# Keeping half of the products in PSUM, giving one rotation to GpSimd, and a new order on TensorE and ScalarE, in a small language-model layer on eight cores

## The chip, the cores and the metric

The kernel runs as one program on the 8 NeuronCores of one Trainium2 chip. Each core takes one sequence of 512 tokens, and the cores do not speak to each other. The metric is the device time in microseconds of the slowest core.

## The reference, cut to what matters

Token embeddings plus a fixed position encoding give h (512 x 256 for each core). Then come an attention-like block and a feed-forward block. The block that this change touches is the first:

```python
k_real = (x @ Wk)                          # x: layernorm of h, 512 x 256; Wk, Wv: 256 x 1024
v = x @ Wv
k = exp(1j * k_real * 10)                  # a phase for each token and channel
rotors = exp(1j * t * freqs)               # a position phase
out_pos   = real(cumsum(v * rotors)            * conj(rotors)) / sqrt(t + 1)
out_assoc = real(cumsum(v * conj(roll(k, 1)))  * k)            / sqrt(t + 1)
out = out_pos * gate0 + out_assoc * gate1
h = h + out @ Wo                           # Wo: 1024 x 256
```

The cumulative sums run over the tokens. The feed-forward block that follows quantises its weights to three values by their mean size, and its activations to 8 bits.

## The kernel before, in words

The 1024 channels are cut into eight tiles of 128 channels, j = 0 to 7. A tile has channels in the partitions and the 512 tokens in the free dimension. Complex numbers are kept as a cosine part and a sine part, so that one tile of products is 128 x 4 x 512: two parts for positions, two for keys.

One tile goes through four engines. The order on each engine is written out by hand, and semaphores tie the engines together.

- **TensorE**: `project_key` and `project_value` (6 matmuls of 512 columns each, because the fp32 operands are split into fp16 halves), `turns` (the position phase in turns), `drop_turns` and `drop_key_turns` (take the whole turns off in PSUM), `project_out` (16 fp32 matmul records of 256 columns, from `rot` into `o_ps`).
- **ScalarE**: for keys and for positions each a rounding (`round_key`, `round_turns`), a conversion (`whole_key_turns`, `whole_turns`) and three table functions (`key_trig`, `rotor_trig`). It also takes the high halves of the weights, by quarters (`take_highs`, 0 to 3).
- **VectorE**: `position_products` and `key_products` multiply v by the phases and the gate (a [128, 1] pointer scalar). `scans` makes the cumulative sum: it adds an even and the next odd token and accumulates the pairs, so a scan has 256 elements; four scans a tile. `fill` adds the even product to get the sums in between. `turn_positions` and `turn_keys` multiply by the phases again, 1024 elements each. `split_quarters` takes the low halves of the weights.
- **GpSimd**: `add_pairs` adds the two position parts to the two key parts, in `rot`.

`keys`, `mem`, `rot` and `prod` have two or three buffers. In PSUM, `uv_ps[j % 2]` holds the key phase and the value of tile j side by side, so that TensorE and ScalarE work one to two tiles ahead of VectorE; `turn_ps[r % 2]` holds position phases.

Around the tiles: `take_highs(1)` stands on ScalarE ahead of the first key's rounding. In tile 7 VectorE makes `w_mean` and `w_scale` (the mean sizes of the feed-forward weights) once all four scans have been issued; ScalarE waits for them, rounds 2 x 2048 columns of weights (line 456) and takes the signs of half of them (line 462), and only then reads `h2` out of `o_ps` (line 471). `project_last` on TensorE adds the last tile from `att[0]` and `att[1]`, which VectorE makes.

## Time and profile before

| | us |
|---|---|
| median of 3 runs | 130.17 (130.1 to 133.25) |
| the profiled execution, whole | 131.74 |
| its span on the slowest core (core 0) | 129.9 |
| spans of the other cores | 126.4 to 128.6 |
| VectorE busy on core 0 | 108.8 (84%) |
| TensorE busy | 101.0 (78%) |
| ScalarE busy | 85.6 (66%) |
| GpSimd busy | 29.9 (23%) |

The profile is one execution on its slowest core. A row of the timeline gives the start, the duration, the engine, the line of the kernel, the operation, what it writes and reads, and how many instructions are merged in it; in brackets stands how long the engine had been idle and who ended that. Durations overlap with the next instruction by some hundredths of a microsecond, so the distance from start to start is what an instruction occupies its engine for. A duration of a merged row runs from the first start to the last end. The 1.8 us by which the profiled time exceeds its span lie outside the instructions.

### The profile page before, as it was taken

To read this page: it belongs to the slowest core of one execution; us is meant where nothing else is said; L and a number is where in the kernel's file an instruction comes from. 1 tells how busy PE (TensorE), PEld (TensorE's weight loads), DVE (VectorE), ACT (ScalarE), POOL (GpSimd) and SP (SyncE) were. 2 spreads that over 40 slices of the span, in tenths; PEclk is the share of its full clock that TensorE was granted. 3 is DMA by queue.
4 is the path that set the end of the run, shared out by engine and by line. 5 is a ranking of instruction groups with operands and counts; after the bars stand their busy time and mean duration, and the time that the engine had idled before them with its cause. 6 is when DMAs were issued, how large, how long until landed. Compare 5 with 4: busy or idle time off the path is not lost.

```text
span 129.9 us, 1511 instructions; the slowest of 8 cores (126.4 to 129.9 us)
## 1 busy us (share of the span) xinstructions
PE 101.0 (78%) x498; PEld 66.6 (51%) x498; DVE 108.8 (84%) x192; ACT 85.6 (66%) x141; POOL 29.9 (23%) x33
## 2 busy tenths in 40 slices
PE   0149398648639999999999939759798997986991
PEld 0029294213113575748384808648497842445680
DVE  1503968999999999999999999999959459999981
ACT  3099025869479379696977989007978758793920
POOL 4670310002402403307034070246205300000000
PEclk9999959996865799999999995999999999999999
DMA  4783889200000007900000000000000000000013
GB/s 95 120 231 127 123 228 366 92 0 8 0 0 0 3 0 229 383 33 0 5 0 0 0 0 0 0 0 0 0 0 0 8 0 0 0 0 0 5 40 121
DMA packets 3223, 7.20 MB, mean 55 GB/s; under 512 B 784, under 2 KB 1552, under 8 KB 2832
## 3 DMA queue, kind: packets, MB, share of 16 engines
q1 hardware_dynamic: 2736, 6.43, 17.4%
q0 software_dynamic: 192, 0.52, 1.5%
q10 hardware_dynamic: 288, 0.16, 0.4%
q8 instruction: 4, 0.07, 0.2%
q14 instruction: 3, 0.02, 0.1%
HBM read 6.59 MB, written 0.52 MB: 55 GB/s over the span
## 4 chain that ended last, share of the span: by engine, by line
DVE 42%; PE 23%; issue 15%; ACT 9%; DMA 8%; POOL 1%; DVEq 0%; POOLq 0%; ACTq 0%
DVE mem L868 11%; PE uv_ps L574 6%; DMA h<-emb,idx 6%; DVE rot L891 6%; DVE prod L853 6%; DVE mem L876 5%; ACT hid L501 2%; PE o_ps L617 2%; DMA idx<-tokens 2%; PE turn_ps L702 2%; DVE rot L885 2%; PE o_ps L740 1%; PE o_ps L560 1%; PE uv_ps L740 1%; PE uv_ps L702 1%
## 5 line engine op out<-in xcount | busy, mean ns | idle before, releaser
L617 PE MATMUL o_ps<-out_w,rot 128*128 128x256 f32 x112 | 27.6, 402 | 4.3 <-POOL rot L318 4.3
L318 POOL TENSOR_TENSOR rot<-rot 128x1024 f32<-128x1024 f32 x7 | 16.5, 2360 | 52.8 <-DVE rot L891 52.8
L617 PEld LDWEIGHTS o_ps<-out_w,rot 128*128 128x128 f32 x112 | 22.0, 201 | 8.7 <-POOL rot L318 4.7
L868 DVE TENSOR_TENSOR_SCAN mem<-prod 128x256 f32<-128x256 f32 x32 | 19.6, 669 | 0.1
L574 PE MATMUL uv_ps<-x_parts,key_w 128*128 128x512 f16 x48 | 14.2, 441 | 0.0
L574 PE MATMUL uv_ps<-x_parts,value_w 128*128 128x512 f16 x42 | 11.9, 428 | 0.0
L553 PE MATMUL uv_ps<-ident 128*128 128x128 f32 x68 | 11.2, 326 | 0.0
L553 PEld LDWEIGHTS uv_ps<-ident 128*128 128x128 f32 x68 | 10.9, 243 | 0.1
L876 DVE TENSOR_TENSOR mem<-mem,prod 128x512 f32<-128x512 f32 x16 | 10.6, 697 | 0.0
L858 DVE SCALAR_TENSOR_TENSOR prod<-uv_ps,smalls,key 128x1024 f32<-128x1024 f32 x8 | 10.2, 1278 | 0.1
L853 DVE SCALAR_TENSOR_TENSOR prod<-uv_ps,smalls,rotor 128x1024 f32<-128x1024 f32 x8 | 10.2, 1280 | 0.0
L885 DVE TENSOR_TENSOR rot<-mem,rotor 128x1024 f32<-128x1024 f32 x8 | 10.0, 1246 | 0.0
L348 ACT ACTIVATE rounded_rotor<-turn_ps 128x512 f32<-128x512 f32 x8 | 4.8, 599 | 7.7 <-PE turn_ps L540 7.7
L891 DVE TENSOR_TENSOR rot<-mem,key 128x1024 f32<-128x1024 f32 x8 | 9.8, 1220 | 0.0
L456 ACT ACTIVATE hid<-hid,round_bias,w_scale 128x2048 f32<-128x2048 f32 x2 | 4.1, 2088 | 7.3 <-DVE w_scale L917 7.3
L574 PEld LDWEIGHTS uv_ps<-x_parts,key_w 128*128 128x128 f16 x48 | 5.2, 108 | 6.5 <-issue 2.5
L574 PEld LDWEIGHTS uv_ps<-x_parts,value_w 128*128 128x128 f16 x42 | 4.5, 110 | 6.6 <-issue 3.0
L540 PE MATMUL turn_ps<-time_bits,freq_pieces 12*128 12x512 bf16 x8 | 2.9, 437 | 6.0 <-DVE freq_pieces L787 6.0
L361 ACT ACTIVATE rotor<-turn_ps 128x512 f32<-128x512 f32 x8 | 4.8, 594 | 4.0 <-PE turn_ps L546 4.0
L606 PE MATMUL uv_ps<-whole_key,minus_turn 128*128 128x512 f16 x8 | 3.3, 412 | 5.0 <-ACT whole_key L377 5.0
L801 DVE TENSOR_TENSOR h<-h,encoding 128x256 f32<-128x256 f32 x4 | 1.6, 418 | 6.1 <-DMA h<-emb,idx 6.1
L546 PE MATMUL turn_ps<-whole_rotor,minus_turn 128*128 128x512 f16 x8 | 3.5, 440 | 4.0 <-ACT whole_rotor L355 4.0
(123 smaller groups left out, 199.9 us busy)
## 6 DMA issues: line engine op xcount, KB each, us to landing
hid<-w_value SPq DMA_DIRECT2D x4, 256.0 KB, 6.6
hid<-w_key SPq DMA_DIRECT2D x4, 256.0 KB, 7.4
out_w<-w_out SPq DMA_DIRECT2D x1, 1024.0 KB, 9.9
hid<-w_up SPq DMA_DIRECT2D x1, 1024.0 KB, 6.6
...
```

The costliest lines, as they stand in the source:

```text
L318: pool.tensor_tensor(r[:, 0:2, :], r[:, 0:2, :], r[:, 2:4, :], ALU.add).then_inc(pair_ready, 1)
L348: act.activation(rounded_rotor[r % 2][:, :], turn_ps[r % 2][:, :], ACT.Copy, bias=ROUND_UNIT).then_inc(turn_rounded, 1)
L361: act.activation(rotor[:, r, 0, :], turn_ps[r % 2][:, :], ACT.Abs).then_inc(turn_abs, 1)
L553: pe.matmul(bank[:, 0:P], ident[:, :], ident[:, :], start=True, stop=True)
L574: mm = pe.matmul(dest, weights[:, w, q, k, cols], x_parts[:, x, k, :], start=n == 0, stop=n == 3 * DT - 1 and not more, skip_group_check=more)
L617: return pe.matmul(o_ps[:, i, :], part[:, tokens_of_tile], out_w[:, j, :], start=start, stop=stop, skip_group_check=True)
L853: dve.scalar_tensor_tensor(prod[j % 2][:, 0:2, :], v_twice(j), gate[:, j, 0:1], rotor[:, j, :, :], ALU.mult, ALU.mult).then_inc(prod_ready, 1)
L858: dve.scalar_tensor_tensor(prod[j % 2][:, 2:4, :], v_twice(j), gate[:, j, 1:2], key[j % KEYS][:, :, 0:T], ALU.mult, ALU.mult).then_inc(pro ...
L868: r = dve.tensor_tensor_scan(m[:, s, 2:T + 2:2], q[:, s, 0:T:2], q[:, s, 1:T:2], 0.0, ALU.add, ALU.add)
L876: dve.tensor_tensor(m[:, parts, 1:T + 1:2], m[:, parts, 0:T:2], q[:, parts, 0:T:2], ALU.add).then_inc(filled, 1)
L885: dve.tensor_tensor(rot[j % 2][:, 0:2, :], mem[j % 2][:, 0:2, 1:T + 1], rotor[:, j, :, :], ALU.mult).then_inc(turned, 1)
L891: dve.tensor_tensor(rot[j % 2][:, 2:4, :], mem[j % 2][:, 2:4, 1:T + 1], key[j % KEYS][:, :, 1:T + 1], ALU.mult).then_inc(post_ready, 1)
```

## The change

- VectorE writes each product tile in two instructions of 512 elements in place of one of 1024: the even tokens go to PSUM (`even_prod`, the two banks of `uv_ps[0]`, one for positions, one for keys), the odd ones to a new SBUF buffer. Scans and fills read the even products from PSUM and the odd ones (or `mem`) from SBUF. The buffers are single, so each pair's products wait for the fill of the tile before.
- `turn_positions` moves from VectorE to GpSimd, for all eight tiles, and so does the sum that gives `att[0]`.
- VectorE's order within a tile becomes: position products, scans, fill; key products, scans, fill; splits; `turn_keys`.
- PSUM is given out anew: all keys use the bank `turn_ps[1]`, all position phases from r = 2 on use `turn_ps[0]`, and the values alternate between the two banks of `uv_ps[1]`. `project_key(j + 1)` therefore waits for `key_trig(j)`, and `turns(r + 1)` for `rotor_trig(r)`.
- TensorE and ScalarE get a new order for this, and run one tile ahead with the keys. `project_out` is cut into two halves, with `turns` between them.

The diff, cut to its core:

```diff
+        even_prod = [uv_ps[0][:, i * T:(i + 1) * T].rearrange("p (a t) -> p a t", a=2) for i in range(2)]
         def u_ps(j):
-            return uv_ps[j % 2][:, 0:T]
+            return turn_ps[1][:, :]
         def v_ps(j):
-            return uv_ps[j % 2][:, T:2 * T]
+            return uv_ps[1][:, j % 2 * T:(j % 2 + 1) * T]
+        def rotor_ps(r):
+            return turn_ps[1 if r == 1 else 0][:, :]
...
+            def turn_positions(j):
+                pool.wait_ge(filled, 2 * j + 1)
+                if j >= 2:
+                    pool.wait_ge(out_done, j - 1)
+                pool.tensor_tensor(rot[j % 2][:, 0:2, :], mem[j % 2][:, 0:2, 1:T + 1], rotor[:, j, :, :], ALU.mult
+                                   ).then_inc(turned, 1)
             for j in range(CT - 1):
+                turn_positions(j)
                 add_pairs(j)
+            turn_positions(CT - 1)
+            pool.wait_ge(turned, CT)
+            r = rot[(CT - 1) % 2]
+            pool.tensor_tensor(att[0][:, :], r[:, 0, :], r[:, 1, :], ALU.add).then_inc(last_sums[0], 1)
...
+            round_turns(2)
+            whole_turns(2)
             take_highs(1)
             round_key(0)
             whole_key_turns(0)
             key_trig(0)
-            round_key(1)
-            whole_key_turns(1)
-            round_turns(2)
-            whole_turns(2)
-            key_trig(1)
...
             def project_key(j):
-                if j >= 2:
-                    pe.wait_ge(trig_ready, j - 1)
+                if j == 0:
+                    pe.wait_ge(rotor_ready, 2)
+                else:
+                    pe.wait_ge(trig_ready, j)
...
             project_key(0)
-            drop_key_turns(0)
             turns(2)
             project_value(1)
-            project_key(1)
-            drop_key_turns(1)
+            drop_key_turns(0)
...
+                if j + 1 < CT:
+                    project_key(j + 1)
                 if j + 2 < CT:
                     drop_turns(j + 2)
                 if 1 < j + 1 < CT:
+                    project_value(j + 1)
+                if j + 1 < CT:
                     drop_key_turns(j + 1)
-                if j + 2 < CT:
-                    project_key(j + 2)
-                    project_value(j + 2)
-                if j + 3 < CT:
-                    turns(j + 3)
                 if j >= 1:
-                    project_out(j - 1)
+                    project_out(j - 1, 0)
+                if j + 3 < CT:
+                    turns(j + 3)
+                if j >= 1:
+                    project_out(j - 1, 1)
...
+            def products(j, pair, factors):
+                if j >= 1:
+                    dve.wait_ge(filled, 2 * (j - 1) + pair + 1)
+                for n, dest in enumerate((even_prod[pair], odd_prod[pair][:, :, :])):
+                    r = dve.scalar_tensor_tensor(dest, v_twice(j)[:, :, n:T:2], gate[:, j, pair:pair + 1],
+                                                 factors[:, :, n:T:2], ALU.mult, ALU.mult)
+                r.then_inc(prod_ready, 1)
...
-            for j in range(1, CT):
+            for j in range(CT):
                 position_products(j)
+                scans(j, 0)
+                fill(j, 0)
                 key_products(j)
-                scans(j, 0)
                 scans(j, 1)
...
-                fill(j, 0)
                 fill(j, 1)
-                if j < CT - 1:
-                    turn_positions(j)
-                    turn_keys(j)
+                if j + 1 < QUARTERS:
+                    split_quarters(j + 1)
+                turn_keys(j)
```

VectorE, one tile in the middle of the loop, before (`prod` are the products, `mem` the sums, `rot` the turned sums):

```order
L853 SCALAR_TENSOR_TENSOR prod<-uv_ps,smalls,rotor 128x1024
L858 SCALAR_TENSOR_TENSOR prod<-uv_ps,smalls,key 128x1024
L868 SCALAR_TENSOR_TENSOR mem<-prod 128x256 x4
L876 TENSOR_TENSOR mem<-mem,prod 128x2x256 x2
L885 TENSOR_TENSOR rot<-mem,rotor 128x1024
L891 TENSOR_TENSOR rot<-mem,key 128x1024
```

The same tile in the changed kernel:

```order
L869 SCALAR_TENSOR_TENSOR uv_ps<-uv_ps,smalls,rotor 128x512
L869 SCALAR_TENSOR_TENSOR odd_prod<-uv_ps,smalls,rotor 128x512
L889 SCALAR_TENSOR_TENSOR mem<-uv_ps,odd_prod 128x256 x2
L898 TENSOR_TENSOR mem<-mem,uv_ps 128x2x256
L869 SCALAR_TENSOR_TENSOR uv_ps<-uv_ps,smalls,key 128x512
L869 SCALAR_TENSOR_TENSOR odd_prod<-uv_ps,smalls,key 128x512
L889 SCALAR_TENSOR_TENSOR mem<-uv_ps,odd_prod 128x256 x2
L898 TENSOR_TENSOR mem<-mem,uv_ps 128x2x256
L906 TENSOR_TENSOR rot<-mem,key 128x1024
```

The positions' rotation has left the engine, and each step now stands right behind the one whose result it reads.

ScalarE before the first key, in the changed kernel (before, the rows at lines 367 and 374, which are `round_turns(2)` and `whole_turns(2)`, stood behind the second key's rounding):

```order
L431 ACTIVATE x_parts<-o_ps 128x2x256 x2
L367 ACTIVATE rounded_rotor<-turn_ps 128x512
L374 ACTIVATE whole_rotor<-rounded_rotor 128x512
L422 ACTIVATE value_w<-hid 128x512
L422 ACTIVATE key_w<-hid 128x512
L390 ACTIVATE rounded_key<-turn_ps 128x512
L396 ACTIVATE whole_key<-rounded_key 128x512
```

The two rows of position phases now stand ahead of the weights' second quarter (line 422) and of the first key.

VectorE in tile 7, in the changed kernel:

```order
L869 SCALAR_TENSOR_TENSOR odd_prod<-uv_ps,smalls,key 128x512
L889 SCALAR_TENSOR_TENSOR mem<-uv_ps,odd_prod 128x256 x2
L918 TENSOR_SCALAR w_mean<-turn_ps 128x2
L921 RECIPROCAL w_scale<-w_mean 128x2
L922 TENSOR_SCALAR taps<-smalls,w_mean 128x24
L898 TENSOR_TENSOR mem<-mem,uv_ps 128x2x256
```

`w_scale` still follows the last scan of the tile; one fill that stood behind it (line 876, x2, before) now stands ahead of it.

## Rows read from the trace of the kernel before

**Rows 1.** The page's head.

```profile
span 129.9 us, 1511 instructions; the slowest of 8 cores (126.4 to 129.9 us)
```

**Rows 2.** Timeline of VectorE, tile 4: start, duration, what.

```profile
58.87 1.28 DVE L853 SCALAR_TENSOR_TENSOR prod<-uv_ps,smalls,rotor 128x1024 f32<-128x1024 f32 x1
...
61.25 2.44 DVE L868 TENSOR_TENSOR_SCAN mem<-prod 128x256 f32<-128x256 f32 x4
63.61 1.26 DVE L876 TENSOR_TENSOR mem<-mem,prod 128x512 f32<-128x512 f32 x2
64.80 1.21 DVE L885 TENSOR_TENSOR rot<-mem,rotor 128x1024 f32<-128x1024 f32 x1
...
67.07 1.27 DVE L853 SCALAR_TENSOR_TENSOR prod<-uv_ps,smalls,rotor 128x1024 f32<-128x1024 f32 x1
```

**Rows 3.** Timeline of VectorE, tile 0 and the start of tile 1.

```profile
21.21 1.28 DVE L853 SCALAR_TENSOR_TENSOR prod<-uv_ps,smalls,rotor 128x1024 f32<-128x1024 f32 x1
22.53 1.27 DVE L868 TENSOR_TENSOR_SCAN mem<-prod 128x256 f32<-128x256 f32 x2
23.84 0.69 DVE L876 TENSOR_TENSOR mem<-mem,prod 128x512 f32<-128x512 f32 x1
...
25.91 1.28 DVE L858 SCALAR_TENSOR_TENSOR prod<-uv_ps,smalls,key 128x1024 f32<-128x1024 f32 x1
...
31.46 1.28 DVE L853 SCALAR_TENSOR_TENSOR prod<-uv_ps,smalls,rotor 128x1024 f32<-128x1024 f32 x1
```

**Rows 4.** Groups of VectorE instructions by form: shapes, count, busy us, mean ns.

```profile
L876 DVE TENSOR_TENSOR mem<-mem,prod 128x512 f32<-128x512 f32 x16 | 10.6, 697 | 0.0
...
L984 DVE SCALAR_TENSOR_TENSOR hid<-uv_ps,taps,hid 128x511 f32<-128x511 f32 x4 | 3.0, 746 | 0.3 <-ACT hid L491 0.2
...
L824 DVE TENSOR_TENSOR x_parts<-o_ps,x_parts 128x512 f16<-128x512 f32 x2 | 1.4, 692 | 1.6 <-ACT x_parts L412 1.6
...
L996 DVE TENSOR_REDUCE hmax<-o_ps 128x1 f32<-128x512 f32 x2 | 1.4, 678 | 0.0
```

**Rows 5.** Timeline of VectorE in the feed-forward part.

```profile
115.97 0.68 DVE L996 TENSOR_REDUCE hmax<-uv_ps 128x1 f32<-128x512 f32 x1
116.57 0.68 DVE L996 TENSOR_REDUCE hmax<-o_ps 128x1 f32<-128x512 f32 x1
```

**Rows 6.** Timeline of ScalarE ahead of the first key.

```profile
19.83 0.62 ACT L403 ACTIVATE value_w<-hid 128x512 f16<-128x512 f32 x1
...
22.44 0.60 ACT L371 ACTIVATE rounded_key<-uv_ps 128x512 f32<-128x512 f32 x1 [1.47 <-PE uv_ps L574]
```

**Rows 7.** Timelines of tile 7: VectorE, then ScalarE, TensorE, GpSimd.

```profile
83.46 1.27 DVE L853 SCALAR_TENSOR_TENSOR prod<-uv_ps,smalls,rotor 128x1024 f32<-128x1024 f32 x1
...
88.36 0.17 DVE L917 RECIPROCAL w_scale<-w_mean 128x2 f32<-128x2 f32 x1
...
89.99 1.43 DVE L885 TENSOR_TENSOR rot<-mem,rotor 128x1024 f32<-128x1024 f32 x1
...
88.56 4.08 ACT L456 ACTIVATE hid<-hid,round_bias,w_scale 128x2048 f32<-128x2048 f32 x2 [7.30 <-DVE w_scale L917]
...
95.31 1.70 ACT L471 ACTIVATE h<-o_ps,roots 128x256 f32<-128x256 f32 x4 [0.77 <-PE o_ps L617]
...
92.28 3.85 PE L617 MATMUL o_ps<-out_w,att 128*128 128x256 f32 x16 [0.81 <-DVE att L928]
...
88.74 2.94 POOL L325 TENSOR_TENSOR rounded_rotor<-ident,taps 128x128 f32<-128x128 f32 x3 [2.77 <-DVE taps L918]
```

**Rows 8.** GpSimd's line 318 (durations in ns), and TensorE's timeline, two tiles apart by one.

```profile
L318 POOL TENSOR_TENSOR rot<-rot x7: 2349/2363/2365, 31.6 to 83.6; 128x1024 f32<-128x1024 f32 x7
...
61.59 0.38 PE L546 MATMUL turn_ps<-whole_rotor,minus_turn 128*128 128x512 f16 x1
...
68.58 0.38 PE L546 MATMUL turn_ps<-whole_rotor,minus_turn 128*128 128x512 f16 x1
```

**Rows 9.** A window: its us, busy PE, PEld, DVE, ACT, POOL, granted clock, DMA.

```profile
38.00:40.00 2.00, 1.83 (x5) 0.73 (x6) 2.00 (x3) 1.30 (x4) 0.00 (x0) 0.50 0.00 0
```

82 lines of the change are left out of this document (29 added, 53 removed).

## The prediction

> **What bounds the kernel now.** I read the head of the page, then VectorE's timeline through the tiles, then the last tile on all engines. The profiled execution took 131.74 us for a span of 129.9 us [rows 1]. In the middle of the loop VectorE's instructions lie end to end: one tile from 58.87 to 67.07, 8.20 us, with no idle time between rows [rows 2]. TensorE's own tile, from one `drop_turns` to the next, takes 68.58 − 61.59 = 6.99 us [rows 8], so it runs ahead and then waits. From 21.21 us [rows 3] to the end of tile 7 VectorE sets the time. There the reader should see a second chain close behind: ScalarE waits for `w_scale`, works without a gap, and was idle for only 0.77 us before it read `h2` at 95.31 us [rows 7]. So the end moves with the later of two things: the last sums, and `w_scale` plus ScalarE's work behind it.
>
> **What an instruction costs VectorE.** From [rows 2]: products of 1024 elements (61.25 − 58.87) / 2 = 1.19 us; a scan (63.61 − 61.25) / 4 = 0.59; a fill (64.80 − 63.61) / 2 = 0.60; a rotation (67.07 − 64.80) / 2 = 1.135. The pitch is 0.09 under the duration in each non-scan row (1.28 against 1.19, 0.69 against 0.60). Two further facts come from tile 0 [rows 3], where each step stands right behind the one that it reads. Products to scan takes 22.53 − 21.21 = 1.32 in place of 1.19, and two scans to the fill 23.84 − 22.53 = 1.31 in place of 1.18. A dependent neighbour costs **0.13 us**: the full duration and 0.04. The steady tile pays none of this, because every step has another one between it and what it reads.
>
> **The price of PSUM.** No row has a scan or fill that reads PSUM. A three-operand product with a pointer scalar from PSUM takes 746 ns for 511 elements, an SBUF fill of 512 takes about 690 (697 mean with the disturbed last ones), a two-operand subtraction from PSUM 692, a reduction from PSUM 678 [rows 4], and two such reductions start 116.57 − 115.97 = 0.60 us apart [rows 5]. So the 0.06 us of the products goes with the pointer scalar, and I take scans and fills at their old price. The upper bound is 0.06 more for each. For writing PSUM there is no row at all; the nearest is the product of 0.66 us pitch (746 ns less 0.09) that writes SBUF. I take 0.66 for both halves, with 0.06 less or more for the PSUM half as bounds. The Trainium skill, Perfetto Trace Analysis, Optimizing Scalar/DVE Operations, gives VectorE about 60 ns of access overhead an instruction on SBUF and about 125 ns on PSUM. By that rule scans and fills would each pay some 65 ns more and the tile would be no faster than before. The reductions' 0.60 us pitch from PSUM does not agree with it [rows 5].
>
> **A tile after.** Four products of 512 at 0.66 = 2.64 (before 2.38), four scans 2.36, two fills 1.20, one rotation 1.135 (before two): 7.33 us. Five neighbours are now dependent: products to scans and scans to fill, twice, and the fill to `turn_keys`: 5 × 0.13 = 0.65. Sum **7.98 us against 8.20**. GpSimd takes the moved rotation at 2.36 us [rows 8], as many elements and two inputs as its addition has: 4.72 us a tile, hidden while it stays under 7.98. It starts after the first fill, 3.4 us into the tile, and ends at 5.8; `turn_keys` begins at about 6.8, the addition at 8.1. `out_done` for `rot` comes long before.
>
> **TensorE and ScalarE.** Their waits are all new. After the addition of tile j − 1 (2.5 us into tile j) TensorE has two halves of `project_out`, the turns, a key, `drop_turns`, a value: the same 6.99 us [rows 8], so about 1 us idle a tile. Key j + 2 starts 6.4 us into tile j and its phases are ready near 12.4; VectorE wants them at 19.4. Values have a similar 6 us to spare. `take_highs` and the loads of the feed-forward weights move a few us later and are wanted only in tiles 5 and 6. All this I cost at nothing; the cover is those 6 us.
>
> **The first tile.** Here the cover is missing. ScalarE now waits for `turns(2)`, which TensorE issues behind `project_key(0)`: that ended as `round_key(0)` began, 22.44 [rows 6], plus 0.34 for one matmul (0.38 long, [rows 8]) = 22.78. Then rounding and conversion 1.17 (0.60 + 0.03 and 0.54), the second quarter's two highs 1.03, which stood at 19.83 before, in idle time [rows 6]. `round_key(0)` starts at 24.98, 2.54 late, so key products start at 25.91 + 2.54 = 28.45 [rows 3]. VectorE finishes its first half at 21.21 + 1.45 + 1.31 + 0.60 = 24.57 and idles 3.9 us, with no rotation to fill it. From key products to tile 1 took 31.46 − 25.91 = 5.55; now 0.13 more for the smaller products and 0.13 for scans to fill, 0.13 less since the splits stand between fill and rotation: 5.68. Tile 1 starts at **34.13, which is 2.67 late**.
>
> **The rest of the sum.** Tiles 1 and 2 hold two splits each (1.19 together, and the bubble before the rotation goes): 7.98 + 1.06. Tile 7 starts at 34.13 + 6 × 7.98 + 2 × 1.06 = 84.13, 0.67 after the old 83.46. In tile 7 `w_scale` started 88.36 − 83.46 = 4.90 in [rows 7]. Now products, scans, fill, products, scans stand ahead: 1.45 + 1.31 + 0.60 + 1.45 + 1.18 + 0.17 = 6.16. It starts at 90.29, 1.93 late. ScalarE is then free at 94.54 + 1.93 = 96.47 and `h2` is read 1.16 late. The sums are ready sooner: GpSimd's addition for tile 6 starts 0.7 late, TensorE without its old 0.81 us of idle reaches the last projection at about 92.1 instead of 92.28 [rows 7], GpSimd has `att[0]` by 91.4 (1.2 estimated, half of 2.36), VectorE `att[1]` near 93.5, and `o_ps` is ready at 95. Behind `h2` nothing changes. Sum: **+1.2 us**, 132.9 against 131.74. The profiled time is 1.57 above the median, through core 0 alone (the others span up to 128.6); on the median of 130.17 it makes **131.4 us**.
>
> **The rivals.**
> 1. *PSUM reads cost 0.06* on each of six instructions a tile (if the product's surplus is the source's and not the scalar's): 0.36 × 6, with 0.18 in tile 0 and 0.30 in tile 7 up to `w_scale`, 44 instructions: +2.6, in all 134.0 us. It decides from 0.03 an instruction on (1.4 us more over 44 is past 2%). For: only a handful of rows separate the two causes. Against: [rows 4, 5]. Chance 0.20. It is the slower case that I fear most. The skill's figure of 125 ns, above, would come out here.
> 2. *The clock.* TensorE has long gaps between 24 and 34 us now. At the granted clock of 0.50 (the 1.2 GHz level) it was at after such gaps [rows 9], its tile would take up to twice 6.99. Once the slow stretch outlasts the 6 us of cover, VectorE waits 2 to 4 us: 133.5 to 135.5. Against: the slow stretches in the trace ended by themselves as work became dense. 0.06.
> 3. *GpSimd beside VectorE.* In tile 7 a rotation took 1.43 us beside GpSimd's line 325 [rows 7], and 1.21 alone [rows 2]: 18%. On 4.72 us a tile that is 0.85, over 7.5 tiles +6.4, 137.8 us. Against: GpSimd's addition ran beside the products with no loss, 1.27 us at 83.46 [rows 7] as against 1.28 at 21.21 with GpSimd idle [rows 3]. The Trainium skill, SBUF — State Buffer, Who interferes with whom, says that a VectorE instruction contends with GpSimd's reads only if both its inputs are in SBUF; by that rule only `turn_keys` and the splits are exposed, when GpSimd rests. The trace agrees. 0.03.
> 4. *No bubbles.* If dependent neighbours cost nothing here, 0.26 in tile 0, 0.52 twice, 0.65 four times and 0.39 in tile 7 go: 4.3 less, 127.1 us. Against: tile 0 shows them each time. 0.06.
> 5. *The change does not do what it says*, say because stride-2 reading of PSUM is slow or something unforeseen waits: 0.08, half of it within 2%, 0.03 slower, 0.01 faster.
>
> **How the numbers follow.** The forecast keeps 0.57; 0.13 a tile for PSUM writes either way gives 130.4 to 132.4. The 2% bound is 2.6 us (127.6 and 132.8), about what a measurement here can tell. Same: 0.57 + 0.04 = 0.61. Slower: 0.20 + 0.06 + 0.03 + 0.03 = 0.32. Faster: 0.06 + 0.01 = 0.07. The range 129.9 to 134.6 holds the forecast, rival 1 and half of rival 2.
>
> **What would show it.** In the changed profile: tile pitch on VectorE 7.98; scans 0.59 and fills 0.60 apart; 3.9 us idle before the first key products; no idle after; `w_scale` 6.16 us into tile 7; ScalarE without idle before `h2`. Scans at 0.65 mean rival 1, idle VectorE in tiles 2 to 4 rival 2, longer scans only while GpSimd is busy rival 3. The prediction falls if `h2` comes late through anything but `w_scale`.

## The result: 135.44 us, 3 to 4% slower

| us | before | after |
|---|---|---|
| median | 131.75 (130.1 to 133.25, 5 runs, the first three among them) | 135.44 (134.94 to 135.96, 5 runs) |
| the profiled execution, whole | 131.74 | 134.94 |
| its span on the slowest core | 129.9 | 133.1 |
| spans of the other cores | 126.4 to 128.6 | 127.7 to 132.9 |

The ratio is 1.034, with a 95% interval from 1.022 to 1.047. It is above 135.44 / 131.75 = 1.028, since ratios here leave out the executions in a slower state that every kernel now and then falls into, while medians, ranges and counts of cores take in all. So the change costs 3.7 us by the medians and some 4.5 by the ratio. The forecast was 131.4 us in a range of 129.9 to 134.6, so the result lies above it. The head of the page, and the busy time (share of the span, instructions) of each engine, answer to [rows 1]:

```profile
span 133.1 us, 1554 instructions; the slowest of 8 cores (127.7 to 133.1 us)
...
PE 104.8 (79%) x498; PEld 68.6 (52%) x498; DVE 104.1 (78%) x199; ACT 86.0 (65%) x141; POOL 47.8 (36%) x42
```

VectorE has 4.7 us less to do, as the change intends, and is busy for 78% instead of 84%. The view of the cores (us from first to last instruction, mean granted TensorE clock) says where to look:

```profile
core 1: 128.5 us, clock 0.946
core 2: 133.1 us, clock 0.884
```

Two executions in one: cores like 1 end near 128.5 us, cores 2 and 3 at 133. I read core 1 first, since there the forecast can be checked nearly without the clock.

**Core 1.** VectorE's timeline in tile 0 and at the start of tile 1 (start, duration, what; in brackets the idle time before and who ended it), beside [rows 3]:

```profile
18.05 0.76 DVE L869 SCALAR_TENSOR_TENSOR uv_ps<-uv_ps,smalls,rotor 128x512 f32<-128x512 f32 x1
...
20.80 0.69 DVE L898 TENSOR_TENSOR mem<-mem,uv_ps 128x512 f32<-128x512 f32 x1
25.25 0.76 DVE L869 SCALAR_TENSOR_TENSOR uv_ps<-uv_ps,smalls,key 128x512 f32<-128x512 f32 x1 [3.77 <-ACT key L408]
...
30.95 0.75 DVE L869 SCALAR_TENSOR_TENSOR uv_ps<-uv_ps,smalls,rotor 128x512 f32<-128x512 f32 x1
```

From tile 0 to tile 1 it is 30.95 − 18.05 = 12.90 us (forecast 34.13 − 21.21 = 12.92), with 3.77 us idle ahead of the key products (forecast 3.9). Each core's clock starts at its own first instruction and its inputs land at their own time, so only distances compare. Tile 4, beside [rows 2]:

```profile
57.25 0.75 DVE L869 SCALAR_TENSOR_TENSOR uv_ps<-uv_ps,smalls,rotor 128x512 f32<-128x512 f32 x1
57.91 0.74 DVE L869 SCALAR_TENSOR_TENSOR odd_prod<-uv_ps,smalls,rotor 128x512 f32<-128x512 f32 x1
58.76 1.27 DVE L889 TENSOR_TENSOR_SCAN mem<-uv_ps,odd_prod 128x256 f32<-128x256 f32 x2
60.06 0.69 DVE L898 TENSOR_TENSOR mem<-mem,uv_ps 128x512 f32<-128x512 f32 x1
60.67 0.75 DVE L869 SCALAR_TENSOR_TENSOR uv_ps<-uv_ps,smalls,key 128x512 f32<-128x512 f32 x1
...
65.35 0.75 DVE L869 SCALAR_TENSOR_TENSOR uv_ps<-uv_ps,smalls,rotor 128x512 f32<-128x512 f32 x1
```

The tile takes 65.35 − 57.25 = **8.10 us** (forecast 7.98, before 8.20). Products are 0.66 apart although the first writes PSUM; scans, 1.30 for two with the step to the fill, and the fill, 0.61, read PSUM at their old price. What is off is the step from the products to the scans: 58.76 − 57.91 = 0.85, in tile 0 still 0.78 (18.71 to 19.49). In tile 1 it is 0.77 still. From tile 2 on, the tile from which the program has the scans wait for `turned` or `post_ready` as well, such a neighbour costs 0.19 instead of 0.13; that the second wait is the reason fits this and was not tried by itself. Twice 0.06 a tile makes the 0.12.

Tile 7, VectorE and then ScalarE, beside [rows 7]:

```profile
81.54 0.75 DVE L869 SCALAR_TENSOR_TENSOR uv_ps<-uv_ps,smalls,rotor 128x512 f32<-128x512 f32 x1
...
87.82 0.17 DVE L921 RECIPROCAL w_scale<-w_mean 128x2 f32<-128x2 f32 x1
...
93.91 1.57 ACT L484 ACTIVATE h<-o_ps,roots 128x256 f32<-128x256 f32 x4
```

`w_scale` comes 6.28 us into the tile (forecast 6.16), and ScalarE reads `h2` without having been idle. Counted from the first products `h2` stands at 93.91 − 18.05 = 75.86; before it was 95.31 − 21.21 = 74.10 [rows 3, 7]. That is 1.76 later where 1.16 was forecast: 0.59 more from tiles 1 to 6, 0.12 in tile 7, and 0.11 less elsewhere. Behind `h2` it is 128.5 − 93.91 = 34.6 us, as before (129.9 − 95.31 = 34.6). On a core like this one the working held to 0.6 us. Cores 0, 4 and 6 have the same distance, 75.88 or 75.89; in the kernel before it is 73.7 to 74.2 on all eight.

**Core 2.** Stretches of core 2: its us, busy PE, PEld, DVE, ACT, POOL, then the granted clock, DMA share and GB/s:

```profile
76.00:80.00 4.00, 4.00 (x20) 3.55 (x20) 3.83 (x7) 3.80 (x9) 2.19 (x1) 1.00 0.00 0
80.50:82.50 2.00, 0.00 (x0) 0.00 (x0) 2.00 (x3) 0.00 (x0) 0.82 (x1) 0.81 0.00 0
...
84.00:86.00 2.00, 1.91 (x5) 1.55 (x6) 1.97 (x4) 0.00 (x0) 1.00 (x2) 0.50 0.00 0
...
110.00:120.00 10.00, 9.57 (x37) 4.77 (x36) 8.49 (x14) 7.84 (x13) 0.00 (x0) 0.81 0.00 0
```

From 76 to 80 us TensorE is busy throughout, at 1.00 (the 2.4 GHz level). Then it waits 4.0 us for GpSimd's addition. Within half a microsecond of its last matmul the clock goes to 0.81, so the lower level is there ahead of the fall to 0.50 (1.2 GHz), which lasts from 83.0 to 89.6 us. Then the clock comes back to 0.81 and stays there to the end. Core 1 has the same wait and the same fall to 0.50, from 83.9 to 87.2, but 1.00 before and behind it. Three groups of work on TensorE's timeline of core 2:

```profile
84.09 6.67 PE L632 MATMUL o_ps<-out_w,rot 128*128 128x256 f32 x16 [4.04 <-POOL rot L332]
90.59 2.27 PE L627 MATMUL o_ps<-h,sqrt_diags 128*128 128x256 f32 x8
92.69 4.38 PE L632 MATMUL o_ps<-out_w,att 128*128 128x256 f32 x16
```

The first and the last of them on core 1:

```profile
84.18 5.25 PE L632 MATMUL o_ps<-out_w,rot 128*128 128x256 f32 x16 [4.03 <-POOL rot L332]
...
90.99 3.62 PE L632 MATMUL o_ps<-out_w,att 128*128 128x256 f32 x16
```

Most of the delay is the longer stay at 0.50: the projection of tile 6 takes 6.67 instead of 5.25 us. Behind it, at 0.81, the last projections take 4.38 instead of 3.62 us (1.21 times; 1 / 0.81 is 1.23). So on core 2 TensorE sets `h2`, and ScalarE waits for it:

```profile
96.05 0.84 ACT L484 ACTIVATE h<-o_ps,roots 128x256 f32<-128x256 f32 x2 [2.15 <-PE o_ps L632]
```

`h2` comes 2.1 us after core 1's, and the part behind it takes 133.1 − 96.05 = 37.05 instead of 34.6. Together 4.6 us: the slowest core sets the time, and its tail ran at 0.81. The 0.50 stretch alone is enough to put TensorE behind: on cores 5 and 7, whose tail ran at 1.00, ScalarE waits 1.30 and 0.54 us for it, and only on cores 0, 1, 4 and 6 it does not wait.

### The profile page after: what moved, and what is told of

Its sections match the earlier page's. It is cut to its first block, busy times and chain, and to the rows that moved or that the text cites. A ratio compares the mean times of both kernels' runs of the same rounds, so it can differ in the third digit from the quotient of the medians.

```text
span 133.1 us, 1554 instructions; the slowest of 8 cores (127.7 to 133.1 us)
## 1 busy us (share of the span) xinstructions
PE 104.8 (79%) x498; PEld 68.6 (52%) x498; DVE 104.1 (78%) x199; ACT 86.0 (65%) x141; POOL 47.8 (36%) x42
## 4 chain that ended last, share of the span: by engine, by line
DVE 43%; PE 28%; issue 10%; ACT 8%; DMA 6%; POOL 3%; DVEq 0%; POOLq 0%
DVE mem L889 13%; PE o_ps L632 8%; DVE uv_ps L869 7%; DVE odd_prod L869 6%; DMA h<-emb,idx 4%; DVE rot L906 4%; PE turn_ps L719 3%; DVE mem L898 3%; PE o_ps L729 2%; PE uv_ps L706 2%; POOL rot L332 2%; PE o_ps L757 2%; PE uv_ps L757 2%; PE uv_ps L719 2%; PE o_ps L627 2%
## 5 line engine op out<-in xcount | busy, mean ns | idle before, releaser
L324 POOL TENSOR_TENSOR rot<-mem,rotor 128x1024 f32<-128x1024 f32 x8 | 17.5, 2184 | 14.0 <-DVE mem L898 14.0
L889 DVE TENSOR_TENSOR_SCAN mem<-uv_ps,odd_prod 128x256 f32<-128x256 f32 x32 | 20.3, 678 | 1.4
L587 PE MATMUL turn_ps<-x_parts,key_w 128*128 128x512 f16 x48 | 14.2, 442 | 3.0 <-ACT key L408 3.0
L898 DVE TENSOR_TENSOR mem<-mem,uv_ps 128x512 f32<-128x512 f32 x16 | 11.1, 693 | 0.5
L587 PEld LDWEIGHTS turn_ps<-x_parts,key_w 128*128 128x128 f16 x48 | 5.0, 108 | 9.4 <-ACT key L408 3.6
L869 DVE SCALAR_TENSOR_TENSOR uv_ps<-uv_ps,smalls,key 128x512 f32<-128x512 f32 x8 | 6.0, 753 | 3.8 <-ACT key L408 3.8
L869 DVE SCALAR_TENSOR_TENSOR uv_ps<-uv_ps,smalls,rotor 128x512 f32<-128x512 f32 x8 | 6.0, 754 | 0.0
L869 DVE SCALAR_TENSOR_TENSOR odd_prod<-uv_ps,smalls,rotor 128x512 f32<-128x512 f32 x8 | 5.9, 742 | 0.0
L869 DVE SCALAR_TENSOR_TENSOR odd_prod<-uv_ps,smalls,key 128x512 f32<-128x512 f32 x8 | 5.9, 741 | 0.0
L408 ACT ACTIVATE key<-key,half_pi 128x512 f32<-128x512 f32 x8 | 5.9, 736 | 0.0
```

Of the source, the lines that this page charges most:

```text
L324: pool.tensor_tensor(rot[j % 2][:, 0:2, :], mem[j % 2][:, 0:2, 1:T + 1], rotor[:, j, :, :], ALU.mult).then_inc(turned, 1)
L408: act.activation(k[:, 0, 1:T + 1], k[:, 0, 1:T + 1], ACT.Sin, bias=half_pi[:, :], scale=-SIN_SCALE).then_inc(trig_ready, 1)
L587: mm = pe.matmul(dest, weights[:, w, q, k, cols], x_parts[:, x, k, :], start=n == 0, stop=n == 3 * DT - 1 and not more, skip_group_check=more)
L869: r = dve.scalar_tensor_tensor(dest, v_twice(j)[:, :, n:T:2], gate[:, j, pair:pair + 1], factors[:, :, n:T:2], ALU.mult, ALU.mult)
L889: r = dve.tensor_tensor_scan(mem[j % 2][:, 2 * pair + n, 2:T + 2:2], even_prod[pair][:, n, :], odd_prod[pair][:, n, :], 0.0, ALU.add, ALU.add)
L898: dve.tensor_tensor(m[:, parts, 1:T + 1:2], m[:, parts, 0:T:2], even_prod[pair], ALU.add).then_inc(filled, 1)
```

## Experiments on VectorE and GpSimd

The runs went in five groups, each on a chip of its own, with the kernel before beside it: its medians were 132.26, 132.64, 131.35, 130.79 and 131.43 us.

**Tile 0.** The phases of key 0 go ahead of the turns of rotor 2.

```diff
-            round_turns(2)
-            whole_turns(2)
             take_highs(1)
             round_key(0)
             whole_key_turns(0)
             key_trig(0)
+            round_turns(2)
+            whole_turns(2)
```

> The changed kernel with the rounding and conversion of position phase 2 moved behind the first key's phases on ScalarE. The working of the prediction says that the first key products wait 2.5 us for this order: they should start about 2.5 us earlier (5.9 us after the first position products in place of 7.2, since the second quarter's highs go back to idle time and the key waits only for its own chain), VectorE's later steps shift by as much, so 2.4 us less on cores in the same state. Rival: position phase 2, now later, delays the rotor of tile 2 and VectorE waits there instead: less than 1 us gained.

Measured 133.71 us, where the unaltered change beside it gave 136.57. The row on VectorE ahead of the key products:

```profile
24.48 0.76 DVE L869 SCALAR_TENSOR_TENSOR uv_ps<-uv_ps,smalls,key 128x512 f32<-128x512 f32 x1 [1.45 <-ACT key L408]
```

Idle 1.45 us in place of 3.77, and tile 0 takes 10.58 instead of 12.90: the new order of ScalarE's start costs 2.3 us there, as the working had it. At `h2` less of it arrives. On cores 4 to 7, whose tail ran at 1.00, it comes 74.4 to 74.8 us after the first products, 1.1 to 1.4 earlier than the 75.86 above, and ScalarE now waits 0.77 to 1.14 us for TensorE. The 2.9 us between the medians are more than that, and the runs do not say where the rest comes from.

**Even products in SBUF.** Nothing else is altered, so this takes PSUM out of scans and fills.

```diff
-        even_prod = [uv_ps[0][:, i * T:(i + 1) * T]...
+        even_sb = [sb(f"even_sb{i}", [P, 2, T // 2]) for i in range(2)]
+        even_prod = [e[:, :, :] for e in even_sb]
```

> The changed kernel with the even products in an SBUF buffer in place of PSUM; all else as changed. Theory of the port (a VectorE instruction with two SBUF inputs and a GpSimd instruction that reads SBUF hold each other up): scans and fills that run beside GpSimd's rotation or addition get longer, scans up to 1.2 to 2 us, the tile 9 us or more in place of 8.10, 6 us more in all. Rival (the trace's 18% for tap_diags is all there is): 8.10 + 0.4, 3 us more. If PSUM operands themselves cost what the page on trace analysis says (125 against 60 ns), the tile would get shorter, under 7.9. On the clock: if PSUM traffic brings on the 0.81 level, no core shows it here.

Measured 147.37 us, a tile of 9.74. VectorE's scans of one tile:

```profile
64.21 2.21 DVE L890 TENSOR_TENSOR_SCAN mem<-even_sb,odd_prod 128x256 f32<-128x256 f32 x2
...
68.57 1.97 DVE L890 TENSOR_TENSOR_SCAN mem<-even_sb,odd_prod 128x256 f32<-128x256 f32 x2
```

GpSimd's timeline beside them:

```profile
62.94 2.36 POOL L333 TENSOR_TENSOR rot<-rot 128x1024 f32<-128x1024 f32 x1 [3.27 <-DVE rot L907]
...
67.23 2.18 POOL L325 TENSOR_TENSOR rot<-mem,rotor 128x1024 f32<-128x1024 f32 x1 [1.94 <-DVE mem L899]
```

A scan pair with both inputs in SBUF takes 2.21 and 1.97 instead of 1.27 us: 0.94 and 0.70 longer, where GpSimd still had 1.09 and 0.84 us to run as the pair began. VectorE waits for the end of GpSimd's instruction. With one input in PSUM it is 1.27 beside the same instructions. The placement does not make VectorE faster; it is what lets GpSimd work beside it.

**Both products, four scans, both fills.** In tiles 1 to 7 the key products stand ahead of the scans, as in the kernel before, so that hardly a step stands behind the one that it reads.

```diff
                 position_products(j)
+                if j == 0: scans(j, 0); fill(j, 0)
                 key_products(j)
+                if j > 0: scans(j, 0)
                 scans(j, 1)
+                if j > 0: fill(j, 0)
                 fill(j, 1)
```

> The changed kernel with VectorE's order of tiles 1 to 7 as before (both products, four scans, both fills), the rest as changed. This takes away the dependent neighbours but the last (fill to rotation). Theory: five bubbles of 0.13 and two further ones of 0.06 seen in the changed trace cost 0.64 us a tile, so the tile falls from 8.10 to 7.4 to 7.5 and w_scale comes 4 us earlier; the end moves by less, as TensorE, with 6.99 us of work a tile, the additions of GpSimd and the projection of tile 6 take over. Rival: GpSimd's rotation, which now starts after the first fill at 5.6 us, collides with turn_keys (two SBUF inputs) and returns 0.3 to 1 us a tile.

Measured 140.8 us, a tile of 8.90. `turn_keys`, which reads two SBUF tiles, on VectorE:

```profile
57.33 2.71 DVE L906 TENSOR_TENSOR rot<-mem,key 128x1024 f32<-128x1024 f32 x1
```

GpSimd's rotation at that time:

```profile
56.77 2.17 POOL L324 TENSOR_TENSOR rot<-mem,rotor 128x1024 f32<-128x1024 f32 x1 [3.12 <-DVE mem L898]
```

58.94, where the rotation ends, and 1.14 for `turn_keys` itself make the 60.0 at which it ends. The bubbles are gone (0.65 us a tile), and 1.5 us of waiting stand in their place.

**The rotation back on VectorE**, ahead of `turn_keys`; all else as changed.

> The changed kernel with the rotation of the positions back on VectorE, ahead of turn_keys. VectorE's tile: 8.10 + 1.14 less 0.13 for the bubble before turn_keys = 9.1 us, 6 to 7 us more in all. On the clock: GpSimd does 17.5 us less work. If its work brings on the 0.81 level, no core shows it here, as with the kernel before with warm matmuls; if the new order of TensorE does, as many cores show it as in the changed kernel (22 of 32).

Measured 142.92 us, a tile of 9.11 (62.02 to 71.13): the moved rotation is worth 1.0 us a tile, and the price of four products and five bubbles 0.9. All eight cores of the profiled execution had 0.81 from about 80 us on, apart from stretches at 0.50, with less work on GpSimd than before the edit.

**GpSimd's multiply put into the kernel before.** One that nothing reads, of the rotation's size, from `rotor` into a spare tile, behind each addition.

> The kernel before with one more GpSimd multiplication of 1024 elements a tile behind each addition, from the constant rotor into a spare buffer that nobody reads: the moved rotation's load on GpSimd alone. Theory of the port: scans and fills beside it (two SBUF inputs each) stretch, VectorE's tile grows from 8.20 to 9.5 or more. Rival, no contention: 8.20 and the time as before. On the clock: if GpSimd's load brings on the 0.81 level, more cores show it than in the kernel before (27 of 104); if TensorE's new order does, not more.

Measured 144.04 us, a tile of 9.85. The four scans of a tile on VectorE:

```profile
63.91 4.09 DVE L874 TENSOR_TENSOR_SCAN mem<-prod 128x256 f32<-128x256 f32 x4
```

GpSimd beside them:

```profile
64.00 2.28 POOL L323 TENSOR_TENSOR spare<-rotor 128x1024 f32<-128x1024 f32 x1
```

4.09 for four scans against 2.44 in [rows 2]. Data that VectorE never touches hold it up just the same, so it is access to SBUF and no dependence. The Trainium skill, SBUF — State Buffer, Who interferes with whom, says that a VectorE instruction with two SBUF inputs contends with a GpSimd instruction that reads SBUF, and that one with at most one SBUF input, outside the two-port modes, does not; the three collisions and the undisturbed scans of the changed kernel agree with it.

**`w_scale` earlier**: in tile 7 `w_mean`, `w_scale` and the taps stand right behind the first products.

> The changed kernel with only w_mean, w_scale and the taps moved in tile 7 from behind the last scans to behind the first products. If h2 is set by w_scale and ScalarE's 6 us behind it alone, h2 on a core with full clock would come 4.5 us earlier and the kernel be 4 us faster (131.5 us). Mine: TensorE's last projections, which wait for the sums of tile 7, stand within 0.5 us behind ScalarE even at full clock and ahead of it at 0.81, so 0 to 0.5 us off h2 and the same time within 1 us (135.5 to 136.5).

Measured 135.79 us; another variant of the change in the same group, which touches TensorE's matmuls alone, had 134.95. ScalarE on core 1:

```profile
83.49 4.08 ACT L469 ACTIVATE hid<-hid,round_bias,w_scale 128x2048 f32<-128x2048 f32 x2 [3.31 <-DVE w_scale L917]
...
96.31 0.84 ACT L484 ACTIVATE h<-o_ps,roots 128x256 f32<-128x256 f32 x2 [6.85 <-PE o_ps L632]
```

Counted from the first products ScalarE starts 4.8 us earlier, and it waits 6.85 for TensorE. Every core of this execution had 0.81 in the tail. In the other three, seven cores had a mean clock above 0.93, and six of them span 128.3 to 130.4 us, no less than the 127.7 to 130.2 of such cores in the profile of the change. So with a tail at the high clock, too, TensorE's chain ends close to ScalarE's, and to shorten the one alone gave nothing.

## Experiments on the clock

How many cores had a mean granted clock under 0.90 and, behind the stroke, under 0.93, over all executions:

| group | the change, unaltered | edited | before |
|---|---|---|---|
| 1 | 22 / 26 of 32 | gap before `project_out(6)` filled 24 / 24 of 32; tile 0's order 25 / 28 of 40; kernel before with matmuls 0 / 2 of 80 | 19 / 22 of 104 |
| 2 | | SBUF 19 / 30 of 32; order 21 / 22 of 32; rotation 17 / 29 of 32; before with GpSimd's multiply 12 / 28 of 40 | 9 / 14 of 56 |
| 3 | | matmuls before `project_out(5)` 28 / 29 of 48; `w_scale` 24 / 25 of 32; fast version 6 / 6 of 48, with matmuls 0 / 76 of 88 | 8 / 10 of 104 |
| 4 | | change with tiles filled 0 / 4 of 32; fast version lengthened 0 / 1 of 80; before lengthened 0 / 10 of 32 | 11 / 59 of 104 |
| 5 | 26 / 26 of 32 | change with tiles filled 8 / 19 of 48; fast version 6 / 16 of 56 | 10 / 22 of 88 |

The mean only stands in for the level of 0.81, since stretches at 0.50 lower it too. Where a trace shows the level lasting to the end, the mean was 0.85 to 0.88 in the change, but also 0.909 to 0.924 in the fast version with matmuls and 0.914 on a core of the change with tiles filled; one core of the SBUF variant had 0.881 without it. So shares of one kernel beside another's are rough.

**The change again, and TensorE's gap before `project_out(6)` filled.** 17 identity matmuls, ahead of `project_out(6)`:

```diff
                 if j == CT - 1:
+                    pe.wait_ge(trig_ready, CT)
+                    keep_warm(17, turn_ps[1])
```

> The changed kernel as it is, for the core clocks of several executions beside those of the kernel before. Theory A (the 4.0 us for which TensorE stands idle before the out-projection of tile 6, with the restart after it, provokes a granted clock of 0.81 for the rest of the execution): nearly every execution has several cores with a mean clock near 0.86 and a span near 133 us, other cores near 0.94 and 128.5 us; the kernel before has fewer. Theory B (the 0.81 level comes whatever the kernel does): the kernel before shows it in as large a share of its executions, and the ratio on undisturbed cores is about 1.015. Time 135 us by both.

> The changed kernel with 17 small matmuls of the identity ahead of the out-projection of tile 6, which fill TensorE's 4.0 us of idle time in tile 7 (80.2 to 84.2 us). Theory A: the clock stays at 1.00 from 40 us on in every core, no mean clock under 0.92, spans near 128.5 us, 131 us in all (4 less). Theory B: as many cores at 0.86 as without the edit, and about 135 us. Either way the edit cannot shorten an undisturbed core, since ScalarE sets the reading of h2 there.

Measured 136.57 and 136.8 us. The fall to 0.50 at 84 us is gone with the matmuls, the 0.81 is not. On six of eight traced cores it begins at 80 to 83 us, where TensorE waited before, although TensorE now works there. So this gap alone does not bring it. The median of 136.8 hides two kinds of executions: two took 134.5 us, and two 139.0 and 139.6, in which two or four cores had a mean of 0.80 to 0.83. On the traced cores `h2` comes 75.8 to 76.2 us after the first products, and 75.8 to 77.9 in the unaltered change beside it. So the stretch at 0.50 costs up to some 1.7 us ahead of `h2`, whatever the level of 0.81 does behind it.

**The kernel before with nine identity matmuls ahead of `project_out(5)`**, and later the same edit in the changed kernel.

> The kernel before with 9 small matmuls of the identity ahead of the out-projection of tile 5. They fill its own idle stretch at 75.7 to 77.9 us, so that the projection of tile 5 runs at the full clock and ends 1.6 us earlier, and TensorE then stands idle for about 4 us before the projection of tile 6, as in the changed kernel. Theory A: the 0.81 level now appears in this kernel too, with mean clocks near 0.86 and 3 to 4 us more. Theory B: no change in the share of disturbed cores, and the same time within 0.5%, as VectorE sets the end.

> The changed kernel with nine identity matmuls of 128 columns in TensorE's idle time before project_out(5), at the place of tile 6 at which the same matmuls took every 0.81 granted clock out of the kernel before (0 of 80 cores). Theory A (it is the gap ahead of project_out(5), 1.34 us long in the changed kernel, from which the clock comes back at 0.81): hardly any core at 0.81 from 80 us on, and 132.5 to 133.5 us, what the cores with full clock in the tail already give. Theory B (the cause lies elsewhere in TensorE's work and this gap has no part in it): 50 to 70% of the cores with a mean clock under 0.90 as before, 135.5 to 137 us.

Measured 132.06 us (ratio 1.002, from 0.996 to 1.008) in the one case and 134.95 in the other. In the kernel before no core of 80 had a mean under 0.90, and none of the eight traced ones shows 0.81 anywhere; the time stayed the same even so. In the changed one 28 of 48 were under 0.90, and two cores of the profiled execution had 0.81 from 72 us on, before these matmuls ran. The gap at this place is not the change's trouble.

**TensorE's idle time in each steady tile.** In the changed kernel TensorE waits in every tile for GpSimd's addition, as this row of core 2's TensorE in the profile of the change shows:

```profile
59.79 1.99 PE L632 MATMUL o_ps<-out_w,rot 128*128 128x256 f32 x8 [0.83 <-POOL rot L332]
```

Seven matmuls with zero weights, added to `o_ps`, stand there now. The unaltered change ran on the same chip the second time.

```diff
+                for _ in range(7 if 2 <= j < CT - 1 else 0):
+                    pe.matmul(o_ps[:, 0, 0:P], zero[:, :], ident[:, :], start=False, stop=False,
+                              skip_group_check=True)
                 if j >= 1:
                     project_out(j - 1, 0)
```

> The changed kernel with seven matmuls of 128 columns and zero weights, accumulated into o_ps, ahead of the first half of project_out in tiles 2 to 6, where TensorE otherwise idles 0.83 us a tile (a matmul of this kind took 0.12 us). Theory D (the 0.81 level comes from TensorE's idle in every steady tile, 0.83 us in the changed kernel with 55 to 70% of the cores low, 0.17 us in the version with the mixed VectorE order with 12%): at most 15% of the cores under a mean clock of 0.90 and 132.5 to 133.5 us. Rival (a pause in the steady tiles has no part in it): 50 to 70% low, 135 to 137 us.

> The changed kernel, unaltered, as the measure for the next one. In the last job the level of 0.81 came only in stretches of 4 to 14 us, also in the kernel before, so that the matmuls with zero weights had nothing to be measured against. If the lasting 0.81 level belongs to the chip or the hour and not to the kernel, this one shows 132 to 133.5 us and under 15% of its cores below a mean clock of 0.90; if it belongs to the kernel, 50 to 70% of them and 135 to 137 us again.

> The changed kernel with the seven zero-weighted matmuls in TensorE's idle time of tiles 2 to 6, again, on the same chip as the unaltered one. Theory D (idle in every steady tile brings the lasting 0.81): at most 15% of the cores low and 2 to 4 us faster than the unaltered one. Rival (it does not): the same share and time as the unaltered one within 1 us.

The first time 132.86 us (ratio 1.018), on a chip where the traced executions of this kernel and of the two lengthened ones below showed 0.81 for at most 16 us at a time, so it decides nothing about the lasting level. The second time 133.38 (1.016, from 1.007 to 1.026), and the unaltered change 135.18 (1.038, from 1.028 to 1.047). The tail of core 1 in the unaltered change of the second time, as one stretch with the columns as above:

```profile
96.00:128.00 32.00, 30.24 (x181) 21.08 (x180) 24.83 (x59) 23.24 (x35) 3.16 (x7) 0.81 0.01 1
```

TensorE's timeline of core 2 with the tiles filled:

```profile
61.80 1.72 PE L691 MATMUL o_ps<-ident,zero 128*128 128x128 f32 x14
...
79.98 3.62 PE L633 MATMUL o_ps<-out_w,rot 128*128 128x256 f32 x16
...
84.00 3.72 PE L633 MATMUL o_ps<-out_w,rot 128*128 128x256 f32 x16
```

Its tail:

```profile
96.00:128.00 32.00, 24.36 (x168) 15.91 (x166) 24.81 (x55) 20.57 (x30) 3.16 (x7) 1.00 0.05 17
```

TensorE is busy for 30.24 of these 32 us at 0.81 and for 24.36 at 1.00. With the tiles filled the fall to 0.50 in tile 7 is gone too: the projection of tile 6 takes 3.72 instead of 5.25 to 6.67 us. The reason stands in the first two rows. The matmuls take 1.72 us a tile, twice the 0.83 that they were to fill, so TensorE falls behind from tile to tile; it ends the projection of tile 5 at 83.5 us, where it had been done near 79.6, and the waits of 1.34 us before it and of 4.0 us behind it are gone as well. So the edit filled all three gaps at once, of which the two late ones, filled singly, had left half of the cores or more with a low mean; what the 0.83 us a tile did by themselves is not known from it.

The share of cores with a low mean drops from 26 of 32 to 8 of 48 under 0.90, or 19 of 48 under 0.93, so it misses the 15% that was expected for the theory, and the lasting 0.81 is still there on two of the eight traced cores. The time falls by 1.8 of the 3.75 us by the medians, and by some 2.8 of 4.9 by the ratios; by both, about 2 us stay. Part of the gain is no matter of 0.81: with the tiles filled `h2` comes 75.9 to 76.2 us after the first products on all eight traced cores, and 77.0 to 78.3 in the unaltered change, on cores with a tail at 1.00 too (77.0 and 77.1).

**More idle time for TensorE in two other kernels**: one unread VectorE instruction of 512 elements a tile in the fast version below, and in the kernel before.

```diff
+                dve.tensor_scalar(spare[:, :, :], encoding[:, 0:2, :], 1.0, None, ALU.mult)
```

> The version with the mixed VectorE order, the early phases and the early w_scale, with one more VectorE instruction a tile that nothing reads (512 elements from the encoding, estimated 0.6 us from the 0.32 us pitch for 256): a tile of about 8.0 instead of 7.44, and TensorE idle about 0.75 us a tile in place of 0.17. 7 x 0.6 = 4.2 us longer, 130.5 us at full clock. Theory D (idle in every steady tile brings 0.81): 50% or more of the cores low and 133 to 135 us. Rival: 10 to 20% low as without it, 130 to 131.5 us.

> The kernel before with the same unread VectorE instruction in each tile from 1 on: a tile of 8.8 instead of 8.20, TensorE idle 0.6 us a tile more, 135 us at full clock. Theory D: the share of low cores rises from 8 to 25% (the kernel before in the three jobs so far) to 50% or more, and the time to 137 us. Rival: the share stays under 30%, 134 to 136 us.

The instruction cost 0.33 instead of 0.6 us a tile (7.77 and 8.53 us), and the kernels took 129.13 and 131.95 us. In their profiled executions 0.81 lasted 2 to 16 us at a time and was gone by 90 us, but the change with tiles filled was like that in this group too, and the unaltered change was not run there. These two runs decide nothing about the level.

## A version faster than both

Three edits together: tile 0's order from above, `w_scale` behind tile 7's first scans, and VectorE's order

```diff
                 position_products(j)
+                if 0 < j < CT - 1: turn_keys(j - 1)
+                if j > 0: key_products(j, (0,))      # the even half
                 scans(j, 0)
+                if j > 0: key_products(j, (1,))      # the odd half
                 fill(j, 0)
                 scans(j, 1)
                 fill(j, 1)
```

with both halves behind the fill in tile 0, and `turn_keys` at the end of tiles 6 and 7.

> The changed kernel with three edits on VectorE and ScalarE: tile 0's phases ahead of round_turns(2) (2.3 us on record), w_mean and w_scale in the first half of tile 7 in place of behind its last scans, and an order in which a step seldom stands right behind the one that it reads: position products, turn_keys of the tile before, even key products, two scans, odd key products, fill, two scans, fill. Mine: one bubble a tile instead of five and turn_keys outside GpSimd's rotation: 4 x 0.66 + 4 x 0.59 + 2 x 0.60 + 1.135 + 0.13 to 0.19 = 7.5 us a tile, against 8.10; tile 1 about 10.6 after tile 0, tile 7 starting near 76.1 instead of 81.5, w_scale near 79.5, and h2 bound by TensorE's last projections near 87 to 88 instead of 93.9, so 124 us on cores with full clock in the tail and about 128 if most have 0.81. Rival (two-SBUF turn_keys or the splits still meet GpSimd, as in the order tried before: turn_keys up to 2.7): 8.2 us a tile or more and 129 to 131 us. Rival (TensorE becomes the bound at a tile of 7.5, since it holds 6.99 of work and waits for the addition that now ends 4.9 us into the next tile): VectorE idle before key products in tiles 3 to 6, 127 to 131 us.

> The kernel with the three edits and the nine identity matmuls before project_out(5) as well. Theory A of the first kernel here (that gap gives the 0.81): 123.5 to 125 us with hardly a core under 0.90. Theory B: the same time as without them, within 1 us.

> The version with the mixed VectorE order, the early phases and the early w_scale, again, against the kernel before: 126 to 127 us on a chip like the one that gave 126.57, ratio 0.96 to 0.975. By theory D and by the last jobs' shares its cores are low in at most 20%, whatever the unaltered change shows beside it.

Measured **126.57 us**, ratio 0.967 (0.953 to 0.980) to the kernel before. The second time the median was 128.47, with 131.43 for the kernel before, and the fastest executions 126.78 against 129.92. One tile on VectorE, core 5:

```profile
60.18 0.75 DVE L870 SCALAR_TENSOR_TENSOR uv_ps<-uv_ps,smalls,rotor 128x512 f32<-128x512 f32 x1
60.84 0.74 DVE L870 SCALAR_TENSOR_TENSOR odd_prod<-uv_ps,smalls,rotor 128x512 f32<-128x512 f32 x1
61.50 1.21 DVE L908 TENSOR_TENSOR rot<-mem,key 128x1024 f32<-128x1024 f32 x1
62.63 0.75 DVE L870 SCALAR_TENSOR_TENSOR uv_ps<-uv_ps,smalls,key 128x512 f32<-128x512 f32 x1
63.30 1.26 DVE L891 TENSOR_TENSOR_SCAN mem<-uv_ps,odd_prod 128x256 f32<-128x256 f32 x2
64.47 0.72 DVE L870 SCALAR_TENSOR_TENSOR odd_prod<-uv_ps,smalls,key 128x512 f32<-128x512 f32 x1
65.12 0.68 DVE L900 TENSOR_TENSOR mem<-mem,uv_ps 128x512 f32<-128x512 f32 x1
65.71 1.26 DVE L891 TENSOR_TENSOR_SCAN mem<-uv_ps,odd_prod 128x256 f32<-128x256 f32 x2
67.01 0.70 DVE L900 TENSOR_TENSOR mem<-mem,uv_ps 128x512 f32<-128x512 f32 x1
67.61 0.75 DVE L870 SCALAR_TENSOR_TENSOR uv_ps<-uv_ps,smalls,rotor 128x512 f32<-128x512 f32 x1
```

7.43 us a tile. Only the last fill stands behind its own scans, and `turn_keys` starts while GpSimd is idle. The end of tile 7, VectorE and then ScalarE:

```profile
79.82 0.17 DVE L924 RECIPROCAL w_scale<-w_mean 128x2 f32<-128x2 f32 x1
...
84.74 1.65 DVE L940 TENSOR_TENSOR att<-rot 128x512 f32<-128x512 f32 x1
...
88.90 1.70 ACT L484 ACTIVATE h<-o_ps,roots 128x256 f32<-128x256 f32 x4 [2.91 <-PE o_ps L632]
```

`h2` comes 88.90 − 17.96 = 70.94 us after the first products (17.96 on this core), 4.9 earlier than on core 1 of the changed kernel. ScalarE waits 2.91 us for it, so TensorE sets the time here. The last sum takes 1.65 instead of 0.77 us beside GpSimd's, the same collision again. With the nine matmuls before `project_out(5)` the version took 129.15 us: the fall to 0.50 near 81 us went, and 0.81 came from 84 us to the end on most cores. So here the same matmuls brought on low means, under 0.93 on 76 of 88 cores in place of 6 of 48, where in the kernel before they had taken them away. Stretches of core 5 with them, columns as above:

```profile
88.00:124.00 36.00, 34.29 (x204) 24.46 (x203) 26.40 (x62) 23.21 (x35) 3.50 (x8) 0.81 0.02 5
```

Core 5 of the fast version without them:

```profile
80.00:84.00 4.00, 4.00 (x13) 3.21 (x12) 3.93 (x7) 3.98 (x2) 2.48 (x2) 0.58 0.01 2
...
88.00:123.00 35.00, 28.82 (x200) 20.17 (x199) 26.73 (x63) 22.99 (x35) 3.16 (x7) 1.00 0.05 16
```

## Why the prediction was wrong

The forecast was 1.2 us more than before, and side by side it was 3.7 (135.44 − 131.75), or 4.5 by the ratio. The absolute miss of 4.0 us has up to 1.6 us in it that are not the change's: over five runs the kernel before itself had a median of 131.75, not 130.17.

1. **The price of PSUM: right.** Scans, fills and the products that write PSUM kept the old pitch, and rival 1 (134.0 us) falls. The Trainium skill, Perfetto Trace Analysis, Optimizing Scalar/DVE Operations, gives about 60 ns of overhead on SBUF and 125 on PSUM, which by my estimate would be a surcharge of some 65 ns. It does not show: from start to start the fill takes 0.61 after the change, and 0.60 before [rows 2]. The 0.06 of the products goes with the pointer scalar or with what else that instruction has of its own, not with PSUM.
2. **The tile of 7.98 us: mis-sized.** It was 8.10. The bubble was taken from tile 0, where the scan waits for its products alone; from tile 2 on, where the program has it wait for a second thing as well, it costs 0.19. That is 0.6 to 0.7 us up to `w_scale`, and rival 4 (no bubbles) falls.
3. **The first tile: right.** 12.90 against 12.92 us, and the edit took the 2.3 us out of tile 0 again. That all of it reaches `h2` was not so: 1.1 to 1.4 us did.
4. **GpSimd beside VectorE: right for this order**, with the mechanism now shown three times. In the loop it cost nothing, because no instruction with two SBUF inputs met GpSimd there. Rival 3 priced it as 18%; where it does occur it is a wait for the end of GpSimd's instruction, 1.5 us a tile.
5. **`w_scale` sets `h2`: right on cores 0, 1, 4 and 6, wrong on the others.** It came at 6.28 where 6.16 was forecast. But moving it alone gave nothing, since TensorE ended just behind, or after it. "`o_ps` is ready at 95", 1.5 us ahead of `h2`, took TensorE at full clock through the projection of tile 6. It ran at 0.50 for part of it, 5.25 us against 3.72 on core 1 and 6.67 on core 2, so the lead of 1.5 us was not there.
6. **"All this I cost at nothing; the cover is those 6 us" and "Behind `h2` nothing changes": the steps that failed.** VectorE did not wait for TensorE in any tile, so the cover was there. What was not covered is the clock behind it. Rival 2 had it as a slow stretch in tiles 2 to 4 that eats the cover, with 0.06, and the level of 0.50 in mind. The stretch from 24 to 38 us came and cost nothing. The other came near 80 us. On core 2 the clock cost about 2.1 us ahead of `h2`, mostly by the longer stay at 0.50, and 2.5 behind it, where 0.81 lasted to the end. That the result lies near the top of the 133.5 to 135.5 us that rival 2 had is luck: its mechanism, VectorE waiting in tiles 2 to 4, did not occur.

The sum of the parts, on the chip with all three: by the medians 3.75 us for the unaltered change, 1.95 with TensorE's tiles filled; by the ratios some 4.9 and 2.1. What stays is close to the 1.2 of the forecast and 0.6 of bubbles, which core 1's 1.76 shows directly. What goes, 1.8 to 2.8 us, is the clock's part as far as the filling removed it, the stretch at 0.50 and the level of 0.81 together; they were not told apart in the medians. It is less than 4.6, the difference between two cores of one execution, since the slowest core of the kernel before is a late one too: core 0 in the first profile begins its first products at 21.21 us, 1.3 to 3.5 us after the others.

**What stays open** is why the level of 0.81 comes. Shown is that low mean clocks depend on the kernel (26 of 32 cores beside 10 of 88, or 22 by the wider bound, on one chip), that taking away GpSimd's extra rotation, VectorE's new order or tile 0's new order does not remove them, and that keeping TensorE busy through tiles 2 to 7 takes away about half of them or more. Idle time as such is not the cause: in the kernel before with GpSimd's multiply TensorE waits 1.1 to 2.7 us in a tile, and six of the eight traced cores never settle at 0.81, while in the fast version more matmuls brought it on. It starts on pairs of neighbouring cores (0 and 1, 2 and 3, and so on) within 2 us, mostly between 72 and 84 us. What joins a pair was not tried, nor whether the level answers to what all cores of a die do together; the same kernel on fewer cores would tell.
